# A four-stage graph kernel: no clearings behind the gathers, and one semaphore for each place of the gather ring

**Trace summary.** How to read it: one execution, slowest core, us unless ns; L and a number is a source line. 1 busy time by engine, 2 the same in 40 slices (tenths; PEclk the granted TensorE clock), 3 DMA queues, 4 the chain that set the end, 5 groups by cost and what they waited for, 6 DMA issues and landing times.

```text
span 2593.6 us, 39439 instructions
## 1 busy us (share of the span) xinstructions
PE 2026.8 (78%) x10734; PEld 1525.8 (59%) x10734; DVE 1077.9 (42%) x3131; ACT 1107.4 (43%) x2015; POOL 2013.4 (78%) x2688
## 2 busy tenths in 40 slices
PE   1599988987898888999997677776777777776776
PEld 0244444443577775777785466666666666666665
DVE  8877777776332325444444222222222222222222
ACT  4777766665676665876774211111111111111111
POOL 4588888885688885888880777777778777877786
PEclk9989999998999999999998755555555555555555
DMA  4389987885787775777873333333333333333331
GB/s 119 129 292 308 300 273 259 284 281 201 232 259 242 235 238 161 245 238 224 249 248 118 96 96 100 100 91 101 101 96 101 95 96 100 101 96 96 99 97 43
DMA packets 262390, 443.71 MB, mean 171 GB/s; under 512 B 34708, under 2 KB 211031, under 8 KB 255511
## 3 DMA queue, kind: packets, MB, share of 16 engines
q1 hardware_dynamic: 196744, 259.07, 32.8%
q0 software_dynamic: 58224, 119.35, 16.2%
q10 hardware_dynamic: 7200, 62.72, 6.1%
HBM read 360.58 MB, written 80.42 MB: 170 GB/s over the span
## 4 chain that ended last, share of the span: by engine, by line
POOL 54%; issue 18%; PE 16%; DVE 7%; DMA 2%; ACT 2%; DVEq 1%; POOLq 0%; ACTq 0%
POOL gath L779 44%; PE bank L1063 6%; POOL rest L773 5%; POOL early_rest L785 5%; PE bank L1071 2%; PE bank L1013 2%; DMA gath<-table,src_sb 2%; PE bank L1032 1%; DVE region L1522 1%; PE bank L1093 1%; DMA table<-shared 1%; ACT shared L868 0%; PE bank L1108 0%; DVE msg L1561 0%; ACT shared L905 0%
## 5 line engine op out<-in xcount | busy, mean ns | idle before, releaser
L779 POOL DMA_INDIRECT gath<-table,src_sb x1644 | 1595.9, 971 | 432.4 <-issue 401.0
L1013 PE MATMUL bank<-onehot,msg 128*128 128x31 f32 x1662 | 394.4, 391 | 339.5 <-DVE onehot L1467 194.1
L1013 PEld LDWEIGHTS bank<-onehot,msg 128*128 128x128 f32 x1662 | 361.5, 314 | 422.3 <-ACT msg L951 421.5
L951 ACT ACTIVATE msg<-msg 128x384 f32<-128x384 f32 x277 | 144.7, 522 | 1001.8 <-DVE msg L1561 1001.8
L1063 PE MATMUL bank<-unit,halves 128*128 128x500 f32 x1960 | 509.6, 407 | 17.4 <-ACT unit L520 12.3
L520 ACT CAST unit<-region 128x500 fp32r<-128x500 f16 x840 | 453.7, 606 | 126.4 <-PE bank L1063 123.7
L1561 DVE TENSOR_TENSOR msg<-bank,gath 128x384 f32<-128x384 f32 x277 | 154.4, 557 | 815.5 <-issue 424.7
L868 ACT CAST shared<-bank 128x490 f32 x600 | 373.9, 623 | 171.4 <-PE bank L1035 138.6
L1093 PE MATMUL bank<-mw,region 128*128 128x128 f32 x1662 | 425.6, 425 | 0.9 <-DVE shared L1608 0.9
L1063 PEld LDWEIGHTS bank<-unit,halves 128*128 128x128 f32 x1960 | 362.0, 194 | 92.2 <-ACT unit L520 21.5
L1093 PEld LDWEIGHTS bank<-mw,region 128*128 128x128 f32 x1662 | 369.3, 318 | 12.5 <-issue 12.5
(11 more groups left out here) (150 smaller groups left out, 1428.6 us busy)
## 6 DMA issues: line engine op xcount, KB each, us to landing
region<-counts SPq DMA_DIRECT2D x196, 875.0 KB
counts<-shared ACTq DMA_DIRECT2D x50, 1225.0 KB
region<-in_edge_T SPq DMA_DIRECT2D x138, 384.0 KB
gath<-table,src_sb POOLq DMA_INDIRECT x1644
table<-shared SPq DMA_DIRECT2D x36, 256.0 KB, 2.3
table<-parts SPq DMA_DIRECT2D x12, 384.0 KB, 2.6
acc<-in_x SPq DMA_DIRECT2D x12, 256.0 KB, 5.3
shared<-in_x SPq DMA_DIRECT2D x12, 256.0 KB, 6.4
```

What stands on the lines that cost most here:

```text
L779: pool.indirect_dma_start(out=(gath if l > 0 else gath_parts)[:, BT * place + j, :], out_offset=None, in_=table[l], in_offset=bass.Indirec ...
L1013: mm = nc.tensor.matmul(summed_in(l, n)[:, 0:W], of, onehot[:, n % HOTS, j, :], start=(j == 0), stop=(j == BT - 1))
```

**Starting point.**

| What | Value |
|---|---|
| Median of 3 runs | 2592.05 us |
| Profiled execution: time / span | 2593.6 us span (the page gives the span alone) |
| GpSimd busy | 2013.4 us, 78% |
| TensorE busy | 2026.8 us, 78% |
| VectorE / ScalarE busy | 1077.9 / 1107.4 us, 42% / 43% |
| Gathers | 1644, 1595.9 us busy |
| Clearings of 128x128 bf16 (stages 0 to 2) | 813, 185.5 us busy |
| Stretch 700 to 1000 us (stage 1) | TensorE 272.56 us busy of 300, DMA share 0.79 |
| Stretch 2000 to 2500 us (stage 3) | TensorE 356.13 us busy of 500 at a granted clock of 0.53, DMA share 0.35 |
| One block on TensorE in stage 3 | 1.49 us of sums, 1.63 us of edge products |
| Third gather of a block ends / VectorE's add starts (stage 3) | 2016.52 / 2018.21 us, 2021.10 / 2022.83 us |

**Reference program.**

```python
def _sage_conv(x, src, dst, W_l, b_l, W_r):
    msg_sum = jax.ops.segment_sum(x[src], dst, num_segments=N)
    deg = jax.ops.segment_sum(jnp.ones((src.shape[0],), x.dtype), dst, num_segments=N)
    agg = msg_sum / jnp.maximum(deg, 1.0)[:, None]
    return agg @ W_l.T + b_l + x @ W_r.T
...
    h1 = jax.nn.relu(_sage_conv(x, src, dst, W_l1, b_l1, W_r1))
    h2 = jax.nn.relu(_sage_conv(h1, src, dst, W_l2, b_l2, W_r2))
    h2 = h2 + h1
    out = _sage_conv(h2, src, dst, W_l3, b_l3, W_r3)
...
    msg_in = jnp.concatenate([nodes[src], edge_features], axis=1)
    messages = jax.nn.silu(msg_in @ mw1 + mb1)
    aggregated = jax.ops.segment_sum(messages, dst, num_segments=nodes.shape[0])
    upd_in = jnp.concatenate([nodes, aggregated], axis=1)
    updated = jax.nn.silu(upd_in @ uw1 + ub1) @ uw2 + ub2
    return nodes + updated
```

**Patch.** Both kinds of clearing go, with their tiles and semaphores. Each of the 21 places of the ring gets its own semaphore; TensorE waits for each tile's gather in front of that tile's matmuls (stages 0 to 2), and VectorE waits for three semaphores in front of its add (stage 3). To make room for the semaphores, those of a path for edges outside the regular windows are shared between the four stages; the body of that path is under a condition on the number of such edges.

```diff
--- before.py
+++ after.py
@@ -162,8 +162,6 @@
 
 EARLY = 3
 LAPS = 7
-BURST, REST = 2, 1024
-EARLY_REST = 128
 DIRECT = 2
 SPREAD = [(2, 4), (4, 8), (8, 13)]
 assert SPREAD[0][0] == DIRECT and SPREAD[-1][1] == NCH
@@ -312,7 +310,6 @@
         assert halves_at + 4 * NTILE * 2 * D <= gath_at
 
 
-        rest = over("rest", [P, REST], F32, parts_at)
         gath_all = over("gath", [P, LAPS * BT * 3 * D], BF16, gath_at)
         gath_parts = gath_all[:, :].rearrange("p (t m) -> p t m", t=LAPS * BT)
         gath = gath_all[:, 0:LAPS * BT * 2 * D].bitcast(F32).rearrange("p (t d) -> p t d", t=LAPS * BT)
@@ -385,11 +382,8 @@
         prep_act = sem("prep_act")
         left_sum = sem("left_sum")
         flag_ready = sem("flag_ready")
-        gathered = [sem(f"gathered{s}") for s in range(LAPS)]
+        gathered = [[sem(f"gathered{s}_{j}") for j in range(BT)] for s in range(LAPS)]
         onehot_ready = sem("onehot_ready")
-        rested = sem("rested")
-        early_rest = sb("early_rest", [P, EARLY_REST], BF16)
-        early_rested = sem("early_rested")
         block_summed = sem("block_summed")
         added = sem("added")
         lowhot_ready = sem("lowhot_ready")
@@ -429,7 +423,9 @@
                 ["z_mm", "z_ready", "row_mm", "rows_ready", "z_added"]]
         USED[1] = USED[1] + ["sums_done", "degree_ready", "inverse_ready", "small_ready"]
         st = [{n: sem(f"n{k}_{n}") for n in names} for k, names in enumerate(USED)]
-        LEFT = ["idx", "gathered", "onehot", "summed", "added"]
+        LEFT = ["idx", "gathered", "added"]
+        left_onehot = sem("left_onehot")
+        left_summed = sem("left_summed")
         lf = [{n: sem(f"left{l}_{n}") for n in LEFT + (["ef_in", "edge_mm", "pre", "msg"] if l == 3 else [])} for l in range(4)]
 
         def apart(eng):
@@ -767,10 +763,6 @@
 
                     if l == 3:
                         after(pool, pre_ready, n - LAPS + 1)
-                        if n % BURST == 0 and n > 0:
-                            if n > BURST:
-                                pool.wait_ge(rested, n // BURST - 1)
-                            nc.gpsimd.memset(rest[:, :], 0.0).then_inc(rested, 1)
                     else:
                         after(pool, block_summed, BLOCKS_BEFORE[l] + n - LAPS + 1)
                     apart(pool)
@@ -779,10 +771,7 @@
                         pool.indirect_dma_start(
                             out=(gath if l > 0 else gath_parts)[:, BT * place + j, :], out_offset=None, in_=table[l],
                             in_offset=bass.IndirectOffsetOnAxis(ap=src_sb[:, t:t + 1].bitcast(U32), axis=0),
-                        ).then_inc(gathered[place], 16)
-                        if l < 3:
-                            after(pool, early_rested, BT * (BLOCKS_BEFORE[l] + n) + j)
-                            nc.gpsimd.memset(early_rest[:, :], 0.0).then_inc(early_rested, 1)
+                        ).then_inc(gathered[place][j], 16)
                 if l < 2:
                     left_edges(l)
 
@@ -1004,10 +993,10 @@
                 place, fills = slot(l, n)
                 pe.wait_ge(onehot_ready, done + 1)
                 after(pe, added, done - SUM_BANKS[l] + 1)
-                if l < 3:
-                    pe.wait_ge(gathered[place], 16 * BT * (fills + 1))
                 for j in range(BT):
                     t = BT * place + j
+                    if l < 3:
+                        pe.wait_ge(gathered[place][j], 16 * (fills + 1))
                     if l > 0:
                         of = msg[:, n % NMSG, j, :] if l == 3 else gath[:, t, :]
                         mm = nc.tensor.matmul(summed_in(l, n)[:, 0:W], of, onehot[:, n % HOTS, j, :], start=(j == 0), stop=(j == BT - 1))
@@ -1159,7 +1148,7 @@
                             pe.wait_ge(s["gathered"], 16 * t + 16)
                         for c in range(NCH):
                             w = min(CH, NP - c * CH)
-                            pe.wait_ge(s["onehot"], NCH * t + c + 1)
+                            pe.wait_ge(left_onehot, NCH * t + (l * NCH * NT + c + 1))
                             if l > 0:
                                 mm = nc.tensor.matmul(bank[4][:, 0:w], msg_left if l == 3 else gath_left, hot_left[:, 0:w], start=True, stop=True)
                             else:
@@ -1168,7 +1157,7 @@
                                                           start=(a == 0), stop=(a == 2))
                             if l == 0:
                                 mm = nc.tensor.matmul(bank[5][:, 0:w], ones_h[:, :], hot_left_h[:, 0:w, 1], start=True, stop=True)
-                            mm.then_inc(s["summed"], 1)
+                            mm.then_inc(left_summed, 1)
                     pe.wait_ge(s["added"], NCH * NT + 1)
 
             def update(c):
@@ -1447,8 +1436,8 @@
 
                             dve.wait_ge(s["added"], NCH * t + c + 1)
                             nc.vector.tensor_scalar(hot_left, iota_h[:, 0:CH], float(CH * c), left[:, bass.ds(t, 1)],
-                                                    ALU.add, ALU.is_equal).then_inc(s["onehot"], 1)
-                            dve.wait_ge(s["summed"], NCH * t + c + 1)
+                                                    ALU.add, ALU.is_equal).then_inc(left_onehot, 1)
+                            dve.wait_ge(left_summed, NCH * t + (l * NCH * NT + c + 1))
                             to = acc[:, 0, c * CH:c * CH + w]
                             m = nc.vector.tensor_tensor(to, to, bank[4][:, 0:w], ALU.add)
                             if l == 0:
@@ -1556,7 +1545,8 @@
                 def add_features(n):
                     dve.wait_ge(edge_mm, n + 1)
                     place, fills = slot(3, n)
-                    dve.wait_ge(gathered[place], 16 * BT * (fills + 1))
+                    for j in range(BT):
+                        dve.wait_ge(gathered[place][j], 16 * (fills + 1))
                     after(dve, block_summed, BLOCKS_BEFORE[3] + n - NMSG + 1)
                     nc.vector.tensor_tensor(msg[:, n % NMSG].rearrange("p t d -> p (t d)"), edge_bank(n)[:, 0:BT * D],
                                             gath[:, BT * place:BT * (place + 1), :].rearrange("p t d -> p (t d)"), ALU.add).then_inc(pre_ready, 1)
```

**Outcome.** Faster: a run takes 6.3% less time than it did.

The kernel after takes 2428.33 us (median of 4 runs, 2428.18 to 2437.26) against 2591.94 us before: the ratio is 0.9372, with a 95% interval of 0.9356 to 0.9389. That is 164 us less, inside the range of 2425 to 2520 us and 22 us under the 2450 us predicted.

What follows compares the result with a forecast made beforehand. GpSimd's issue of gathers was taken to bound stage 3, with TensorE 91% busy limiting the gain in stages 0 to 2. The sum was 2592 - 114 (stage 3) - 28 (stages 0 to 2) = 2450 us, range 2425 to 2520 us.

Steps and rivals of the forecast that it cites:

- the term that was too small: Stages 0 to 2: without small clearings each gather comes about 0.08 us earlier, 65 us over 813; 28 us counted.
- Stage 3: GpSimd's gather issue bounds it; each clearing costs 0.84 us net, 138 times, 116 us; 114 us counted at the end.
- The size of TensorE's need in stage 3: TensorE, the next bound in stage 3, needs 1.49 + 1.63 = 3.12 us a block, under the new 3.75 us.
- the halving: Stages 0 to 2: TensorE, 91% busy, can regain only its waits for gathers; half of 55 us counted, 28 us.
- Two more waits a block: Waiting for single tiles starts a block's first matmuls earlier; two more waits a block cost about as much.
- The rival: Gathers' descriptors or data back up, stage 3 issues stretch from 1.25 to over 1.5 us: 2683 us; slower by over 0.2%: 0.12.

**Why the prediction was right, and where 22 us came from.**

**The cause.** GpSimd issues one gather per 128 edges, and in the kernel before this issue paces stages 0 and 1 (the first two convolutions) and stage 3 (the message layer, 45% of the span). Every clearing stood in that chain. The whole gain of 164 us comes from the clearings, none from the semaphores: with the clearings gone and the old shared semaphores the kernel took 2424.7 us, and with the new semaphores and the clearings in place 2600.2 us against 2597.2 us before. Putting back the clearings of stage 3 alone gave 2544.8 us, those of stages 0 to 2 alone 2488.5 us. The clock had no part in it: TensorE's mean granted clock differs by at most 0.02 in any stage. Against the forecast of 2450 us, stages 0 to 2 gave 28 us more and stage 3 gave 3 us less; the spans of the two profiles (2593.6 and 2426.4 us) differ by 3.6 us more than the medians do, and so 22 us are left. The time is only 3 us above the lower end of the range of 2425 to 2520 us, so the range had hardly any room for the term that was too small.

**Stage 3: right, in cause and size.** The step was that a clearing of 0.97 us, less 0.13 us of a longer gap, costs 0.84 us, 138 times, and that 114 us of this reach the end. The stage got 111 us shorter, and 114 us longer again when that clearing alone was put back. The gathers' mean cadence went from 1.388 to 1.253 us, and all engines behind them followed.

**The size of TensorE's need in stage 3: wrong, without harm.** I had added 1.49 us of sums and 1.63 us of edge products into a floor of 3.12 us a block. The two overlap: in the kernel before a block's sums start at 2010.94 us and the products that follow at 2012.24 us, 1.30 us later, so that even alone the two take 2.93 us, and blocks overlap too when work is always ready. With one gather in three left out of stage 3 the stage took 2.5 us a block and TensorE was busy for 191 of 200 us (150 of 200 us in the kernel after). The lines are of that run: two stretches (length, busy us of PE, PEld, DVE, ACT and POOL, granted clock, DMA share, GB/s), each followed by TensorE's instructions in it (start us, us, what):

```profile
1590.00:1600.00 10.00, 10.00 (x48) 10.00 (x49) 3.60 (x12) 2.09 (x4) 7.67 (x8) 0.50 0.55 158
...
1592.30 1.33 PE L1002 MATMUL bank<-onehot,msg 128*128 128x31 f32 x6
1593.44 1.63 PE L1082 MATMUL bank<-mw,region 128*128 128x128 f32 x6
1594.86 1.33 PE L1002 MATMUL bank<-onehot,msg 128*128 128x31 f32 x6
...
1650.00:1660.00 10.00, 9.60 (x82) 9.41 (x82) 4.80 (x17) 3.08 (x7) 7.55 (x8) 0.97 0.73 201
...
1652.74 0.75 PE L1002 MATMUL bank<-onehot,msg 128*128 128x31 f32 x6
1653.33 0.91 PE L1082 MATMUL bank<-mw,region 128*128 128x128 f32 x6
1654.08 0.75 PE L1002 MATMUL bank<-onehot,msg 128*128 128x31 f32 x6
```

From sums to sums a block takes 2.56 us at a granted clock of 0.50 (the level of 1.2 GHz) and 1.34 us at one of 0.97 (close to 2.4 GHz). So at the lower level alone the floor is 2.56 us and not 3.12 us: durations that overlap had been added. The conclusion, that gathers stay the bound at 3.75 us a block, holds all the more.

**Stages 0 to 2: the term that was mis-sized.** I worked out that the gathers would come 65 us sooner and counted 28 us, half of TensorE's 55 us of waits for gathers. Measured were 30.0, 19.4 and 6.6 us, 56 us in all. The step that failed is the halving, the view that TensorE limits what the stages can regain. The 56 us lie close to the 55 us of waits, but that is chance, as the next numbers show. The gathers' own cadence tells it: in stage 0 it fell from 1.444 to 1.366 us, 27.3 us over 350 steps, and in stage 1 from 1.338 to 1.250 us, 20.1 us over 230 steps; nearly every microsecond by which the gathers were quicker reached the end of these two stages. TensorE's waits for gathers fell by only 32.4 us in the two, while the stages fell by 49.4 us, so the waits named in the profile are no ceiling. Of the other 17 us, 16 us show as TensorE's own busy time in the two stages (863.8 us before, 848.0 us after, for the same matmuls at nearly the same clock); why the records get shorter stays open. VectorE is busy for 8.6 us less in stage 0 as well (518.0 against 509.4 us), and no run tells whether this has a part in the 2.7 us that stage 0 gained beyond its gathers.

An engine that is 91% busy looked like the bound, but GpSimd hardly ever waited for it: in the kernel before its waits for a free place in stages 0 and 1 add up to 1.1 and 0.3 us, none longer than the 0.17 us that stand before every gather there. With one gather in three left out of stages 0 to 2 the same matmuls fitted into 21 us less of stage 1, and GpSimd then waited 76.7 us for TensorE there. In stage 2 the gathers came 8.5 us sooner (313.15 against 304.65 us from first to last), and about 3 to 7 us of it are seen at the end; the length of this stage varies by as much between runs that have the same code in it (367.5 to 376.5 us without clearings, and 367.6 and 375.4 us in two profiles of the kernel after), so this share is not settled.

**Two more waits a block, set against an earlier start of the first tile: right that it comes to about nothing.** The semaphores alone gave a ratio of 1.0017 (1.0004 to 1.0029). In stage 3, where only the waits are added, they do show: VectorE's add starts 1.87 us after the end of its block's third issue and not 1.73 us (medians over blocks 20 to 249 of the kernel after and of the same kernel with shared semaphores), which is off the path, and the gathers' cadence is 1.253 and not 1.249 us, 3 us over the stage. The earlier start of the first tile was not timed alone; stages 0 and 1 last 660.3 and 342.5 us with it and 660.8 and 341.2 us without it and the extra waits. The Trainium skill, in "DMA: Bandwidth & Descriptors", section "Why a DMA increments its semaphore by 16 and not by 1", wants one semaphore for each slot in flight, because two transfers on one semaphore can satisfy a count before the first has landed. That is a reason of safety and not of time; both kernels here wait for the full count of the transfers they need, and no run here shows such an early pass.

**The rival did not come true.** Without pauses an issue might have stretched from 1.25 to 1.5 us (2683 us in all). It stayed at 1.253 us in stage 3, the mean issue at 946 against 944 ns, and the DMA engines' share in stage 3 rose only from 0.34 to 0.38. What became less even is the landing: the middle 80% of the distances between VectorE's adds went from 3.6 to 4.7 us before to 2.4 to 5.2 us after (blocks 20 to 249), and most adds in the kernel after (start us, us, what, [idle before <-releaser]) are released by the gathers' data:

```profile
1906.22 0.56 DVE L1551 TENSOR_TENSOR msg<-bank,gath 128x384 f32<-128x384 f32 x1 [2.20 <-DMA gath<-table,src_sb]
...
1909.27 0.56 DVE L1551 TENSOR_TENSOR msg<-bank,gath 128x384 f32<-128x384 f32 x1 [1.88 <-DMA gath<-table,src_sb]
...
1914.10 0.56 DVE L1551 TENSOR_TENSOR msg<-bank,gath 128x384 f32<-128x384 f32 x1 [3.65 <-DMA gath<-table,src_sb]
...
1916.76 0.56 DVE L1551 TENSOR_TENSOR msg<-bank,gath 128x384 f32<-128x384 f32 x1 [1.49 <-PE bank L1002]
```

They start 3.05, 4.83 and 2.66 us apart around a pace of 3.76 us a block, but the ring of seven blocks takes this up: none of GpSimd's waits for VectorE in stage 3 is over 0.3 us. The Trainium skill, in "Perfetto Trace Analysis", section "DMA Instruction — SWDGE (GPSIMD)", says that such an instruction's end in a profile is the end of descriptor writing and not of the transfer; the trace of the kernel after agrees: the add at 1909.27 us waits for the gathers' data until 1.72 us after the third issue of its block has ended (1907.55 us), and from block 20 to 249 none starts sooner than 1.71 us after it.

**What to carry to other kernels.**

Where one engine's instructions follow each other at a fixed distance and it waits for no other engine, its cadence times its count is nearly the stage's length: size a change there by the cadence, not by the waits that a busier engine shows, since those were 32 us where the stages gained 49 us. An engine at 91% busy is not thereby the bound; ask which engine never waits for the other. Durations of groups that overlap don't add up to an engine's need; take the distance from start to start where the engine has no idle time (2.56 us here, against a sum of 3.12 us). Changes that come together (pauses out, semaphores split) should be timed apart: here one brought everything, and the other nothing or a loss of 0.2%.

**What the runs showed of the hardware.**

- Two gathers of 128 rows on GpSimd start no closer than 1.24 us, 0.94 us of issue and 0.30 us of gap, in all four stages; in stage 0, at a DMA share of 0.89 while its gathers run, the mean issue is 1.06 us. A clearing between two gathers takes the place of part of the gap: behind it stand 0.17 to 0.19 us. One of 0.12 us costs nothing (cadence 1.252 us), one of 0.22 us adds 0.09 us (1.34 us) and one of 0.97 us adds 0.85 us. By these rows an instruction behind each gather is free up to about 0.12 us (an estimate: 0.30 us less the 0.17 to 0.19 us).
- TensorE's block of six sums (31 columns each) and six edge products (128 columns each), in fp32, takes 2.56 us back to back at a granted clock of 0.50 and 1.34 us at 0.97. The durations of its two groups add up to 3.12 us where the engine often stands idle at a clock of 0.53, and to 2.96 us back to back at 0.50 (1.33 and 1.63 us). Both sums are more than the 2.56 us that a block takes, since neighbouring groups overlap by 0.2 us at each change from one to the other.
- With three gathers counting on three semaphores instead of one, GpSimd's mean issue in stage 3 is 945 to 946 ns and not 942 ns; the cause is not known.
